# Modulation rows read from PSUM, GpSimd adding eps before its rstds with the kernel sums between them, and the in-projection bias as an fp32 product of a one-row matrix

## The edit

- **Modulation rows.** `silu(c)` is made from an exponential on ScalarE and three small VectorE instructions (no second table). PE makes `sa` and `ca` of all batch rows first, into banks 6 and 7 (`MODP`), and adds 1 to `ca` with a product of ones. VectorE's `modulate` reads both from PSUM. The gates go to banks 2 and 3 and are copied to `MOD` later, by two ScalarE copies.
- **Rstds.** VectorE no longer adds eps; GpSimd does, into `ve`, directly before each power. In `modulate` the means of `Hh` now stand first and the norm shift stands before the four shifts.
- **GpSimd's order.** The V exponents move from before the first units to behind the rstds of the fourth to sixth; the kernel's factors and sums stand earlier, between the first rstds; the four memsets follow the last V exponent.
- **In-projection bias.** PE adds `in_b` to the bias product with a one-row product, ScalarE copies it into row 0 of `row_in` (128 rows, the others zero), and each unit takes it with an fp32 product against `pick` (ones in row 0). The bf16 parts go, and inwG is scaled by ScalarE.
- **Other places.** The exponents of `KN` come before the copies on ScalarE's list, the exponent of `Wst` after its first norm. Six weight loads move ahead of `X` rows 1 to 3 on SP, three small ones to ScalarE's queue. Of the eleven `fill` products before the loop two stay; the one in each unit goes. Small products are copied to `misc` by ScalarE.

The diff, cut to its core (declarations of tiles and semaphores left out):

```diff
-                for b in range(1, B):
-                    sp.dma_start(X[:, b], x[b].rearrange("(i p) d -> p i d", p=P)).then_inc(s_x, 16)
                 for dst, src in ((outw, out_w), (wpr[:], W_proj), (wgt[:], W_gate),
                                  (bpc[:], b_proj.rearrange("(d a) -> d a", a=1)),
-                                 (lngc[:], ln_g.rearrange("(d a) -> d a", a=1)),
-                                 (lnbc[:], ln_b.rearrange("(d a) -> d a", a=1)),
-                                 (row_in[:], bass.AP(tensor=in_b.tensor, offset=0, ap=[[0, 3], [1, 2 * D]])),
                                  (row_out[:], bass.AP(tensor=out_b.tensor, offset=0, ap=[[0, 3], [1, D]])),
                                  (row_pj[:, 0:D], bass.AP(tensor=b_proj.tensor, offset=0, ap=[[0, 3], [1, D]]))):
                     sp.dma_start(dst, src).then_inc(s_w, 16)
+                for b in range(1, B):
+                    sp.dma_start(X[:, b], x[b].rearrange("(i p) d -> p i d", p=P)).then_inc(s_x, 16)
...
...
             def rstd(w, h, ready, done, count):
                 pool.wait_ge(ready, count)
+                step.mark(g.tensor_scalar(ve[:, w, h, :], mv[:, w, h, :, 1], LN_EPS, None, ALU.add))
+                step.settle()
                 g.tensor_tensor(rs[:, w, h, :], ve[:, w, h, :], half[:, 0:HT], ALU.pow).then_inc(done, 1)
...
-            v_exponents(0)
-            rstd(0, 0, s_vx, s_rx, 1)
-            v_exponents(1)
-            v_exponents(2)
-            rstd(0, 1, s_vx, s_rx, 2)
-            v_exponents(3)
-            def norm_step(q, h, clear):
-                if clear:
+            def norm_step(q, h):
+                if q > 2:
                     pool.wait_ge(s_n, q - 2)
                 rstd(1, 1 - h, s_vh, s_rh, q)
                 rstd(0, 1 - h, s_vx, s_rx, q + 2)
-                if q <= 2:
...
-                else:
-                    zero_states(q - 5)
+            def kernel_factors(k):
+                half_n = slice(8 * k, 8 * k + 8)
+                step.mark(g.tensor_tensor(KN[:, half_n], KN[:, half_n],
+                                          bc(CB32[:, half_n].unsqueeze(2), [P, 8, P]), ALU.mult))
+            def kernel_sum(n):
+                step.settle()
+                step.mark(g.tensor_tensor(KN[:, 0:n], KN[:, 0:n], KN[:, n:2 * n], ALU.add))
+            rstd(0, 0, s_vx, s_rx, 1)
+            pool.wait_ge(s_cb, 1)
             pool.wait_ge(s_ke, 1)
-            for q in range(1, 2 * B - 1):
-                norm_step(q, q % 2, q > 2)
+            kernel_factors(0)
+            rstd(0, 1, s_vx, s_rx, 2)
+            norm_step(1, 1)
+            kernel_factors(1)
+            norm_step(2, 0)
+            kernel_sum(8)
+            norm_step(3, 1)
+            for n in (4, 2):
+                kernel_sum(n)
+            step.settle()
+            g.tensor_tensor(KP[:, 0:P], KN[:, 0], KN[:, 1], ALU.add).then_inc(s_kp, 1)
+            for q in range(4, 2 * B - 1):
+                norm_step(q, q % 2)
+                v_exponents(q - 4)
+            v_exponents(3)
+            zero_states(0)
             pool.wait_ge(s_n, 5)
             rstd(1, 0, s_vh, s_rh, 2 * B - 1)
-            zero_states(2)
+            zero_states(1)
             pool.wait_ge(s_n, 6)
             rstd(1, 1, s_vh, s_rh, 2 * B)
+            zero_states(2)
             zero_states(3)
...
-            a.activation(scT[:], cT[:], ACT.Silu).then_inc(s_silu, 1)
-            for b in range(B):
-                act.wait_ge(s_mod, b + 1)
-                for m, one in ((0, 0.0), (1, 1.0), (2, 0.0)):
-                    last = a.activation(MOD[:, b, m, :], PS[:, 2 + b, m * D:m * D + D], ACT.Copy, bias=one)
-                last.then_inc(s_me, 1)
...
+            a.activation(ecT[:], cT[:], ACT.Exp, scale=-1.0).then_inc(s_ec, 1)
             act.wait_ge(s_la, 2)
             act.wait_ge(s_iota, 1)
...
-            act.wait_ge(s_mod, B + 1)
-            a.copy(MOD[:, :, 3, :], PS[:, 6, :].rearrange("p (b d) -> p b d", b=B)).then_inc(s_me, 1)
             a.activation(AQ[:], LAT[:], ACT.Exp, scale=float(P)).then_inc(s_aq, 1)
-            act.wait_ge(s_lb, 16)
-            a.activation(Wst[:, 0:D * NS], Wst[:, 0:D * NS], ACT.Exp,
-                         scale=left[:, 0:1]).then_inc(s_wst, 1)
+            act.wait_ge(s_iwt, 1)
+            act.wait_ge(s_w1, 48)
+            a.copy(inwT[:], PS[:, 0, 0:2 * D]).then_inc(s_iwc, 1)
+            a.activation(inwG[:], PS[:, 0, 0:2 * D], ACT.Copy, scale=lngc[:, 0:1]).then_inc(s_inw, 1)
+            act.wait_ge(s_ptr, 1)
+            a.copy(outwT[:], PS[:, 5, 0:D])
+            a.copy(wprT, PS[:, 5, D:2 * D]).then_inc(s_etr, 1)
+            act.wait_ge(s_rp, 1)
+            a.copy(row_in[0:1, :], PS[0:1, 4, 0:2 * D]).then_inc(s_rc, 1)
+            act.wait_ge(s_gp, 1)
+            for m in range(2):
+                last = a.copy(MOD[:, m].rearrange("p b d -> p (b d)"), PS[:, 2 + m, :])
+            last.then_inc(s_me, 1)
+            act.wait_ge(s_r1, 1)
+            a.copy(misc[:], PS[:, 5, 256:256 + 2 * B + E])
+            a.copy(row_pj[:, D:PJ], PS[0:3, 5, 272:280]).then_inc(s_msc, 1)
...
-                before = step.now()
+                if not first:
+                    step.settle()
+                    row_means(1, o).then_inc(s_vh, 1)
                 if not last:
                     sums_x = step.mark(row_stats(tiles(X, b + h, o), 0, o))
-                if not first:
-                    step.settle(before)
-                    means_h = step.mark(row_means(1, o))
-                if first:
-                    dve.wait_ge(s_me, 1)
                 src, dst = tiles(X, b, h), tiles(Hh, b, h)
-                ca1, sa = (MOD[:, bass.ds(b, 1), m, :].rearrange("p a d -> p (a d)") for m in (1, 0))
+                ca1, sa = mod_row(b, 1), mod_row(b, 0)
+                dve.wait_ge(s_vx, q + 1)
                 for i in range(HT):
                     ins = v.scalar_tensor_tensor(dst[:, i, :], src[:, i, :], mv[:, 0, h, i, 0:1], ca1,
                                                  ALU.subtract, ALU.mult)
                 scaled = step.mark(ins)
-                if not first:
-                    step.settle(means_h)
-                    row_vars(1, o).then_inc(s_vh, 1)
                 if not last:
                     step.settle(sums_x)
-                    means_x = step.mark(row_means(0, o))
+                    row_means(0, o).then_inc(s_vx, 1)
+                if not first:
+                    dve.wait_ge(s_rh, q)
+                    shifts(o).then_inc(s_nb, 1)
                 dve.wait_ge(s_rx, q + 1)
                 step.settle(scaled)
                 for i in range(HT):
                     ins = v.scalar_tensor_tensor(dst[:, i, :], dst[:, i, :], rs[:, 0, h, i:i + 1], sa,
                                                  ALU.mult, ALU.add)
                 shifted = step.mark(ins)
-                if not last:
-                    step.settle(means_x)
-                    row_vars(0, o).then_inc(s_vx, 1)
-                if not first:
-                    dve.wait_ge(s_rh, q)
-                    shifts(o).then_inc(s_nb, 1)
                 step.settle(shifted)
...
             dve.wait_ge(s_x0, 16)
             step.mark(row_stats(tiles(X, 0, 0), 0, 0))
-            for m in range(2):
-                v.tensor_scalar(below[:, m:m + 1], part[0:3], m + 0.5, -1.0, ALU.is_ge, ALU.mult)
-            step.settle()
-            step.mark(row_means(0, 0))
-            step.settle()
-            row_vars(0, 0).then_inc(s_vx, 1)
+            step.settle()
+            row_means(0, 0).then_inc(s_vx, 1)
+            dve.wait_ge(s_mod, B // 2)
             modulate(0, 0, first=True)
-            dve.wait_ge(s_w, 144)
-            dve.wait_ge(s_etr, 1)
-            v.tensor_scalar(inwG[:], inwT[:], lngc[:, 0:1], None, ALU.mult).then_inc(s_inw, 1)
-            dve.wait_ge(s_r1, 1)
-            step.mark(v.tensor_tensor(row_in[:], row_in[:], PS[0:3, 7, 0:2 * D], ALU.add))
-            step.settle()
-            three_parts(row_in[:], part_in[:], part_in[:]).then_inc(s_r1e, 1)
             dve.wait_ge(s_x, 16 * (B - 1))
-            dve.wait_ge(s_me, B)
+            dve.wait_ge(s_mod, B)
             with nc.vector.Fori(1, B) as b:
-                step.enter(b - 1, 12)
+                step.enter(b - 1, 8)
                 modulate(b - 1, 1)
                 modulate(b, 0)
...
-            pe.wait_ge(s_w0, 16)
-            m.transpose(PS[:, 0, 0:D], inw[:, 0, :], ident[:])
-            m.transpose(PS[:, 0, D:2 * D], inw[:, 1, :], ident[:])
+            pe.wait_ge(s_one, 1)
             pe.wait_ge(s_silu, 1)
             pe.wait_ge(s_wm, 16)
             wmf = wm.rearrange("p m d -> p (m d)")
             for b in range(B):
...
+                m.matmul(MODP[:, b].rearrange("p m d -> p (m d)"), bc(scT[:, b:b + 1], [P, P]), wmf[:, 0:2 * D],
+                         start=True, stop=False, skip_group_check=True)
```

(23 more changed lines are left out.)

146 lines of the change are left out of this document (80 added, 66 removed).

## The program it belongs to

```python
mod = (_silu(L0_c) @ L0_wmod).reshape(4, 6, 1, 128)
sa, ca, ga, sb, cb, gb = (mod[:, i] for i in range(6))
ga = (2 * (ga >= 0) - 1) * max(abs(ga), 0.25)          # gb alike
h = _layernorm(x) * (1 + ca) + sa                      # x: (4, 1024, 128)
# mixer: normalised again, projected, convolved, gated, projected back
xn = (h - mean(h)) * rsqrt(var(h) + 1e-05) * ln_g + ln_b
x_proj, z = split(xn @ in_w.T + in_b)
y = ssm_scan(x_proj, A_log, B_param, C_param, log_dt) * silu(z)
x = x + ga * clip(y @ out_w.T + out_b + h, -10.0, 10.0)
# then the experts on _layernorm(x) * (1 + cb) + sb, gated with gb
```

## Where the time went without the edit

| what | us |
|---|---|
| median of three runs | 320.71 (320.54 to 321.7) |
| the profiled execution, its own time | 319.81 |
| its span in the trace | 317.1 |
| PE, VectorE, GpSimd, ScalarE busy | 265.2, 241.1, 173.5, 147.8 |
| VectorE's loop over units 1 to 6 starts | 23.62 |
| last norm shift of the opening stage ends | 60.50 |
| PE starts on the block states (L1305) | 83.16 |
| mixer's end, first VectorE instruction | 102.27 |
| experts, first gathered tile on PE | 171.58 |

### Profiler output for the unedited kernel

The page is one execution under the profiler, slowest core; times in us unless marked ns, Lnnn a source line. Parts: engine busy times, 40 slices in busy tenths (PEclk is TensorE's granted clock), DMA queues, the critical chain, the costliest instruction groups (busy, mean ns, idle before and its releaser), DMA issues.

```text
span 317.1 us, 6528 instructions
## 1 busy us (share of the span) xinstructions
PE 265.2 (84%) x1755; PEld 169.3 (53%) x1756; DVE 241.1 (76%) x932; ACT 147.8 (47%) x371; POOL 173.5 (55%) x194
## 2 busy tenths in 40 slices
PE   0888777996899699859868999999999999999740
PEld 0543434575896377546333456565655655656430
DVE  1899999899984999986990677777777767778730
ACT  3394765863432358732010454645545445455420
...
GB/s 149 204 132 1 1 2 100 292 263 269 182 4 238 291 224 286 236 102 167 53 2 84 90 65 86 65 91 71 68 95 63 80 83 66 86 76 45 17 14 0
DMA packets 47145, 35.22 MB, mean 111 GB/s; under 512 B 4546, under 2 KB 42421, under 8 KB 46994
## 3 DMA queue, kind: packets, MB, share of 16 engines
...
...
## 4 chain that ended last, share of the span: by engine, by line
DVE 29%; POOL 27%; issue 23%; PE 15%; DMA 2%; POOLq 1%; DVEq 1%; ACT 1%; SPq 1%; ACTq 0%
POOL SBk L566 13%; POOL rs L584 9%; POOL out_dram L574 4%; DVE st L798 4%; DVE Hh L831 3%; PE PS L1305 2%; PE PS L1281 2%; DVE Hh L843 2%; DVE SBk L369 2%; DVE mv L805 2%; DMA CP<-in_L_attn_C_param_dram 2%; PE PS L1250 2%; DVE PS L983 2%; DVE PS L985 2%; PE PS L1205 2%
## 5 line engine op out<-in xcount | busy, mean ns | idle before, releaser
L747 ACT ACTIVATE V<-PS,gb1T 128x128 f32<-128x128 f32 x156 | 58.7, 457 | 59.5 <-PE PS L1445 58.1
L484 POOL TENSOR_TENSOR rs<-ve,half 128x4 f32<-128x4 f32 x24 | 24.4, 1018 | 74.9 <-DVE ve L809 72.5
L1454 PE MATMUL PS<-BIG,V 128*128 x312 | 47.4, 292 | 3.4 <-DVE Wst L1163 1.8
L566 POOL DMA_INDIRECT SBk<-rows,idgi x39 | 41.8, 1071 | 12.8 <-issue 7.6
L1454 PEld LDWEIGHTS PS<-BIG,V 128*128 128x128 f32 x312 | 43.5, 196 | 6.3 <-issue 4.5
L574 POOL DMA_INDIRECT out_dram<-Wst,idsi x39 | 39.7, 1017 | 11.1 <-issue 11.1
L1157 DVE TENSOR_SCALAR V<-PS,mv,rs 128x512 f32<-128x512 f32 x39 | 31.4, 806 | 17.0 <-POOL rs L584 16.7
L1437 PE MATMUL PS<-BIG,V 128*128 x78 | 40.6, 602 | 1.6 <-issue 1.6
L584 POOL TENSOR_TENSOR rs<-ve,half 128x2 f32<-128x2 f32 x42 | 30.6, 730 | 11.5 <-DVE ve L1178 10.6
L1147 DVE BATCH_NORM_STATS2 st<-PS 128x6 f32<-128x512 f32 x39 | 27.0, 693 | 8.7 <-PE PS L1439 8.3
L1445 PE MATMUL PS<-ident,V 128*128 128x128 f32 x156 | 25.6, 287 | 0.0
...
## 6 DMA issues: line engine op xcount, KB each, us to landing
...
```

Source lines behind the costliest of these rows:

```text
L566: pool.indirect_dma_start(out=XG[:, u, :], out_offset=None, in_=rows, in_offset=bass.IndirectOffsetOnAxis(ap=idgi[:, t:t + 1], axis=0), bo ...
L747: a.activation(AT[:, u, k, :], PS[:, 3, P * k:P * k + P], ACT.Gelu, bias=gb1T[:, 1, bass.ds(e, 1), k], scale=gb1T[:, 0, bass.ds(e, 1), k]) ...
L1454: m.matmul(dst, AT[:, u, k, :], W2s[:, bass.ds(e, 1), k, :].rearrange("p a d -> p (a d)"), start=(k == 0), stop=False)
```

## Expected

The prediction took VectorE, waiting for GpSimd inside its own instructions, as the bound. Its terms -8.3 - 2.3 + 3.9 - 0.6 + 0.5 = -6.8 gave 313.0 us profiled, 313.9 as median, range 311.2 to 318.6.

## Timing with the edit

Faster: a run takes 1.0% less time than it did.

The changed kernel takes 318.06 us (median of four, 315.83 to 318.48), the kernel before 321.2 beside it (320.54 to 322.44): a ratio of 0.9895, 95% interval 0.9849 to 0.9941, so 3.1 us faster where 6.8 were forecast. Measured again later, it was 317.5 against 322.06, ratio 0.9843 (0.9792 to 0.9893), 4.6 us faster.

What follows compares the result with a forecast made beforehand.

Steps and rivals of the forecast that it cites:

- Start of the loop, -8.3: Ahead of the loop: VectorE, with work removed, starts the loop at 15.3 us instead of 23.62, -8.3 us.
- Steps, -2.3: Six loop steps: VectorE and GpSimd share the bound, together 28.9 us for 31.2 before, -2.3 us.
- Tail, +3.9: Loop's end: VectorE's last half-batch waits for GpSimd's rstd behind two V exponents and a memset, 9.5 us for 5.67, +3.9.
- Conv stage, -0.6: After the last norm shift: PE reaches the block states earlier, -0.6 us of the 1.0 to be had.
- the same work, 21.7: Conv stage: the VectorE and ScalarE chain from last norm shift to block states stays unchanged at 21.7 us.
- That BIG's loads are through before this stage: Conv stage: the kernel sum is ready earlier, so BIG's loads, which wait on it, finish before the stage.
- Mixer, +0.5: Mixer: eps moves from VectorE to GpSimd in front of the power, +0.07 us per half-batch, eight times, +0.5.
- Behind the mixer, nothing: Routing and experts after the mixer: no term in the sum, forecast difference 0.
- The one of PE's half clock in the tail: Loop's end: PE, idle 3 to 4 us, drops to half clock and reaches block states later, +2.2, 316.1 us; chance 0.18.
- PSUM as the slower source: VectorE's scalings and shifts: PSUM reads cost 0.02 us more for each of 64 instructions, +1.2, 315.1 us; chance 0.08.
- GpSimd as the bound: Loop, tail and mixer: eps costs GpSimd 0.46 us, about +2.9 and +2.1 in the mixer, 318.9 us; chance 0.10.
- The loop at half clock: Loop: with fewer fills PE runs at half clock, three half-batches giving +10.6, 324.5 us; chance 0.06.

## Afterwards

### Why the prediction was wrong in size

- **Start of the loop, -8.3.** Right: 15.35 for 15.3, and the rows in PSUM are the reason that the scalings run free (with the rows in SBUF the first four take 2.76 us).
- **Steps, -2.3.** Nearly right: 29.4 for 28.9. The eps on GpSimd took 0.23, not 0.20, and VectorE's units 4.5 to 5.2. This miss of 0.5 and the tail's 0.35 the other way nearly cancel, so that the last norm shift came at 53.9 for 53.7 is in part luck.
- **Tail, +3.9.** Right in mechanism, 3.55 in size (9.22 for 5.67). That the memset would not hold the norm shift is right too (0.16 beside 1.84 of memsets).
- **Conv stage, -0.6.** Wrong: +0.86. The step that failed is "the same work, 21.7". The three copies behind the norm shift wait for the memsets that the change puts beside them; with the memsets away the stretch to the block states is 21.28. PE starts on the block states 22.73 us after the last norm shift, as before (22.66) and not at 22.1. That BIG's loads are through before this stage was right, but PE stands still 1.69 us all the same. The stretch differs by some tenths between profiles of one kernel (43.31 in the second run of the changed kernel, 42.31 for 41.77 in the kernel before with two fewer fills, whose edit lies behind it), so of the +0.86 only the part of the memsets, 0.4, is shown by a run. The kernel before had a row of it, right behind the norm shift of the earlier trace rows, a copy that takes 0.22 us alone:

```profile
60.56 0.72 DVE L900 COPY WPG<-wpr 128x128 f32<-128x128 f32 x1
```

  The Trainium skill states the rule, in "SBUF — State Buffer", section "SBUF: two separate sides": VectorE and GpSimd share a pair of ports that one holds for a whole instruction, and a two-input VectorE instruction takes part only against a GpSimd instruction that reads SBUF, while one in a fast copy mode takes part against any. The rows agree: the two-input norm shift passes the memsets in 0.16 us, the copies take 1.64.
- **Mixer, +0.5.** The term was mis-sized: 0.14 for each half-batch and not 0.07, 1.1 in all. From the means' end the power starts after 0.40 us and not 0.28, since the eps takes 0.23 on GpSimd and its pickup comes to it, and the power itself takes 0.02 more. The other 0.25 of the +1.38 is a wait for PE at half clock, for which the prediction had no term.
- **Behind the mixer, nothing.** This is the step that cost most in the profile, 3.2 us; what it costs in the median lies within the noise (2.2 by the medians, nothing to 1.5 by the ratios). I had no term for it: I treated the routing and the experts as a block that moves as a whole. The block moved, but the fill products in it no longer ended where the first gathered tile lands. In the kernel before they ran partly at half clock, took 6.40 us and ended 0.36 us ahead of the tile; in the changed kernel they ran at full clock, took 5.37 and left 1.74. Three variants of it kept the slow fills and the clock, so the move alone does not do it; why its fills ran at full clock stays open.
- **Rivals.** The one of PE's half clock in the tail came true as a mechanism (3.42 us for 1.88) and cost nothing there, since PE had 1.51 us to spare at the block states; the same mechanism struck where I had not put it. PSUM as the slower source fell: the scalings from PSUM take 1.09 to 1.12 us, those from SBUF 1.12 to 1.14. By the Trainium skill, "VectorE: DVE Perf Modes", section on the TRN2 errata, an instruction from PSUM takes 62 cycles more than one from SBUF. The measurement doesn't show that, and it decides. GpSimd as the bound fell with 0.23 for the eps. The loop at half clock didn't come: the granted clock is 1.00 from 15 to 52 us.

Of the gap between -6.8 and the profile's -1.3, the conv stage makes 1.5, the mixer 0.9 (the eps 0.6 of it), the experts 3.2, the opening 0.1; -0.1 lies before the first gather.
